# Experts and combine of a soft mixture layer written as one stage

## The diff under test

`experts` and `combine` become one function without a barrier between them. Six logit blocks of group 0 come before the experts' transposes and ten among the experts' matmuls; the sums of group 0 are spread there too. The bias is added by four more matmuls per block, from one load of the 64 x 256 biases in place of four loads that broadcast them. The largest value is taken per block from PSUM as it is kept, and the cutting of the results is split into four pieces inside group 1. From then on the sums and reciprocals of a group are taken near the end of that group's own logits and products, and `rsum` has two buffers. The logits have three PSUM banks in place of four, the order of ScalarE's turns is another, and the weights and the turned slots lie in buffers that combine uses later.

```diff
-def experts(nc, m, ps, tag, xacc, yt, ew, eb_in):
...
-def combine(nc, m, ps, tag, xlnT, phi, mct, yt, out):
...
+def experts_and_combine(nc, m, ps, tag, xlnT, phi, mct, yt, ew, eb_in, out):
+    W_RING = 4
     AHEAD = 10
-    TURNS = [("exp", b) for b in range(AHEAD - 4)]
-    for i in range(4):
-        TURNS += [("high", i), ("exp", AHEAD - 4 + i)]
+    EARLY = 6
+    TURNS = [("exp", 0), ("high", 0), ("exp", 1), ("exp", 2), ("high", 1), ("exp", 3), ("high", 2), ("exp", 4), ("high", 3),
+             ("exp", 5), ("exp", 6), ("high", 4), ("exp", 7), ("high", 5), ("exp", 8), ("exp", 9), ("high", 6), ("high", 7)]
     for b in range(AHEAD, EB):
-        TURNS += [("exp", b), ("high", 4 + 2 * (b - AHEAD)), ("high", 5 + 2 * (b - AHEAD))]
+        TURNS += [("exp", b), ("high", b - 2)]
+    TURNS += [("high", EB - 2), ("high", EB - 1)]
     NT = 3
+    LT_RING = 3
+    YC = 4
...
+        w = ct[1][:, :, :].rearrange("p (r j c) n -> p r j (c n)", r=W_RING, j=4).rearrange("p r j (c d) -> p r j c d", c=DC)
+        xT = yp[:, :, :, :].rearrange("p i e d -> p (i e d)").bitcast(F32).rearrange("p (c s) -> p c s", c=DC)
+        bias = sb("bias", [NE, D])
+        LT, SUM, Y = 0, 3, 4
...
         def groups(eng, run):
-            run(0, 0, True, False)
-            with eng.Fori(0, G // 2 - 1) as it:
-                run(2 * it + 1, 1, True, True)
-                run(2 * it + 2, 0, True, True)
-            run(G - 1, 1, True, True)
-            run(G, 0, False, True)
+            run(1, 1, True)
+            with eng.Fori(0, (G - 2) // 2) as it:
+                run(2 * it + 2, 0, True)
+                run(2 * it + 3, 1, True)
+            run(G, 0, False)
         @block.tensor
         def _(pe):
-            def run(g, parity, logits, products):
-                def logits_t(b):
-                    n = EB * g + b
-                    wait(pe, ct_exp, n - 3)
-                    o = ps[:, (LT + b % 4) * BANK:(LT + b % 4 + 1) * BANK]
-                    for i, (xp, pp, c) in enumerate(TERMS):
-                        pe.matmul(o, phi[:, pp, c, b * P:(b + 1) * P],
-                                  xlnT[:, xp:xp + 1, c, bass.ds(g * BANK, BANK)].rearrange("p a n -> p (a n)"),
-                                  start=(i == 0), stop=False)
-                    pe.matmul(o, m.sameneg[0:3 * PS, :], mct[0:3 * PS, bass.ds(g * BANK, BANK)],
-                              start=False, stop=True).then_inc(lt_ready, 1)
+            def logits_t(g, b):
+                n = EB * g + b
+                wait(pe, ct_exp, n - LT_RING + 1)
+                o = ps[:, (LT + b % LT_RING) * BANK:(LT + b % LT_RING + 1) * BANK]
+                for i, (xp, pp, c) in enumerate(TERMS):
+                    pe.matmul(o, phi[:, pp, c, b * P:(b + 1) * P],
+                              xlnT[:, xp:xp + 1, c, bass.ds(g * BANK, BANK)].rearrange("p a n -> p (a n)"),
+                              start=(i == 0), stop=False)
+                pe.matmul(o, m.sameneg[0:3 * PS, :], mct[0:3 * PS, bass.ds(g * BANK, BANK)],
+                          start=False, stop=True).then_inc(lt_ready, 1)
+            def total(g):
+                pe.wait_ge(added, (EB - 1) * (g + 1))
+                wait(pe, r_ready, 2 * g)
+                pe.matmul(ps[:, SUM * BANK:(SUM + 1) * BANK], m.same[:, :], csum[:, :],
+                          start=True, stop=True).then_inc(sum_ready, 1)
+            def turn(i):
+                bg, c = divmod(i, DC)
+                pe.wait_ge(tanh_done, bg + 1)
+                wait(pe, copied, i - 1)
+                for k in range(4):
+                    mm = pe.transpose(ps[:, (Y + i % 2) * BANK + k * P:(Y + i % 2) * BANK + (k + 1) * P],
+                                      yt[:, 4 * bg + k, c * P:(c + 1) * P], m.ident[:, :])
+                mm.then_inc(filled, 1)
+            def expert(b):
+                pe.wait_ge(w_loaded[b % W_RING], 64 * (b // W_RING + 1))
+                wait(pe, e_topped, b - 1)
+                at = (Y + 2 + b % 2) * BANK
+                for j in range(4):
+                    chosen = m.ident[0:NE, 4 * b + j:4 * b + j + 1].broadcast_to([NE, PS])
+                    pe.matmul(ps[32 * j:32 * j + 32, at:at + D], chosen, bias[:, :], start=True, stop=False)
+                for c in range(DC):
+                    for j in range(4):
+                        n0 = (4 * b + j) * PS
+                        mm = pe.matmul(ps[32 * j:32 * j + 32, at:at + D],
+                                       xT[:, c, n0:n0 + PS], w[:, b % W_RING, j, c, :], start=False, stop=(c == DC - 1))
+                mm.then_inc(e_ready, 1)
+            for b in range(EARLY):
+                logits_t(0, b)
+            turn(0)
+            turn(1)
+            pe.wait_ge(b_loaded, 16)
+            for b in range(EB):
+                if b % 4 == 0:
+                    pe.wait_ge(copied, DC * (b // 4 + 1))
+                expert(b)
+                if b < 3:
+                    turn(2 * b + 2)
+                    turn(2 * b + 3)
+                elif b + EARLY - 3 < EB:
+                    logits_t(0, b + EARLY - 3)
+                if b == EB - 3:
+                    total(0)
+            def run(g, parity, logits):
                 def product(i):
                     quarter, zt = divmod(i, 4)
                     if zt == 0:
                         pe.wait_ge(c_ready, EB * (g - 1) + 4 * quarter + 4)
+                        if isinstance(g, int) and g == 1:
+                            pe.wait_ge(y_low, quarter + 1)
+                        if quarter == 0:
+                            pe.wait_ge(x_added, g)
                     for kb in range(4 * quarter, 4 * quarter + 4):
                         for k, (cp, y) in enumerate(((0, 0), (0, 1), (1, 0))):
                             mm = pe.matmul(ps[:, (Y + zt) * BANK:(Y + zt) * BANK + D],
@@ -1291,43 +1269,63 @@
                     if i == EB - 1:
                         mm.then_inc(y_ready, 1)
-                def total():
-                    pe.wait_ge(y_cut, 2)
-                    pe.wait_ge(x_added, g)
-                    pe.wait_ge(added, (EB - 1) * g)
-                    pe.matmul(ps[:, SUM * BANK:(SUM + 1) * BANK], m.same[:, :], csum[:, :],
-                              start=True, stop=True).then_inc(sum_ready, 1)
                 if logits:
                     for b in range(AHEAD):
-                        logits_t(b)
-                        if b == 1 and products:
-                            total()
-                else:
-                    total()
-                if not products:
-                    scales.gather(pe, m, ps[:, GATHER * BANK:GATHER * BANK + P], y_chain, gathered)
+                        logits_t(g, b)
+                        if isinstance(g, int) and g == 1 and b == 0:
+                            pe.wait_ge(y_chain, 2)
+                            pe.matmul(ps[:, Y * BANK:Y * BANK + P], spread[:, :], m.ident[:, :], start=True, stop=True).then_inc(gathered, 1)
                 for i in range(EB):
-                    if products:
-                        product(i)
+                    product(i)
                     if logits and i + AHEAD < EB:
-                        logits_t(i + AHEAD)
+                        logits_t(g, i + AHEAD)
+                    if logits and i == EB - 5:
+                        total(g)
             groups(pe, run)
         @block.scalar
         def _(act):
-            def run(g, parity, logits, products):
+            def exp(g, parity, b):
+                act.wait_ge(lt_ready, EB * g + b + 1)
+                act.activation(ct[parity][:, b, :], ps[:, (LT + b % LT_RING) * BANK:(LT + b % LT_RING + 1) * BANK], ACT.Exp,
+                               scale=m.unscale[:, 0:1]).then_inc(ct_exp, 1)
+            for b in range(EARLY - 1):
+                exp(0, 0, b)
+            act.wait_ge(ve_done, 1)
+            act.activation(sdv[:, :], ve[:, :], ACT.Sqrt).then_inc(sd_done, 1)
+            for b in range(0, EB, 4):
+                act.wait_ge(x_normed, b + 4)
+                act.activation(yt[:, b:b + 4, :], yt[:, b:b + 4, :], ACT.Tanh).then_inc(tanh_done, 1)
+            for b in range(EARLY - 1, EB):
+                exp(0, 0, b)
+            def run(g, parity, logits):
+                first = isinstance(g, int) and g == 1
+                def make_high(b):
+                    act.wait_ge(normed, EB * (g - 1) + b + 1)
+                    act.copy(ctp[1 - parity][:, b, 0:BANK], norm[:, b % NT, :]).then_inc(high, 1)
+                def high_of_y(piece):
+                    at = piece * (EB // YC)
+                    act.wait_ge(y_chain, 8)
+                    act.activation(yp[:, 0, at:at + EB // YC, :], yt[:, at:at + EB // YC, :], ACT.Copy,
+                                   scale=scale[:, 0:1]).then_inc(y_high, 1)
+                if first:
+                    for b in range(NT):
+                        make_high(b)
+                    act.wait_ge(e_ready, EB)
```

(167 more changed lines are left out.)

## The program it belongs to

```python
logits = (jnp.einsum('tzd,ed->tze', x, phi_w) + phi_b).reshape(t, z, n, p)
D = jax.nn.softmax(logits, axis=3)                 # over the slots of one expert
C = jax.nn.softmax(logits, axis=2)                 # over the experts
X_tilde = jnp.einsum('tznp,tzd->npd', D, x)        # dispatch
X_tilde = jnp.clip(X_tilde, -33000.0, 65000.0)
mu = jnp.mean(X_tilde, axis=-1, keepdims=True)
var = jnp.mean(jnp.square(X_tilde - mu), axis=-1, keepdims=True)
X_tilde = jnp.tanh((X_tilde - mu) * jax.lax.rsqrt(var + LN_EPS))
Y_tilde = jnp.einsum('npd,ndH->npH', X_tilde, expert_w) + expert_b[:, None, :]   # experts
Y = jnp.einsum('tznp,npH->tzH', C, Y_tilde)        # combine
```

## Baseline

| | |
|---|---|
| median of 3 runs | 5019.5 us (5015.24 to 5023.99) |
| profiled execution | 5020.52 us, span 5018.8 us |
| TensorE busy (matmul) | 4491.1 us, 89% |
| VectorE busy | 4100.7 us, 82% |
| ScalarE busy | 3120.2 us, 62% |
| GpSimd busy | 1218.3 us, 24% |
| mean granted TensorE clock | 0.949 of full speed |

### One profiled run, no edit

One profiled execution on the slowest core, in us unless ns is written; L12 is line 12 of the kernel. 1 busy time (PEld: TensorE's weight loads), 2 busy tenths in 40 slices (PEclk: granted clock), 3 DMA queues, 4 the chain that ended last, 5 costly groups with the idle time before them and its releaser, 6 DMA issues. The chain is left out here.

```text
span 5018.8 us, 97312 instructions
## 1 busy us (share of the span) xinstructions
PE 4491.1 (89%) x40302; PEld 1983.9 (40%) x40302; DVE 4100.7 (82%) x4679; ACT 3120.2 (62%) x5855; POOL 1218.3 (24%) x1201
## 2 busy tenths in 40 slices
PE   5799999999997899689887999999999979987998
PEld 3322223222234566356552222232222346653655
DVE  5699998999885888477747999989998769874776
ACT  2377988889995444233334789988899944432333
POOL 2000001100003677244301000011000117763442
PEclk9899999999998899799988999999999989997999
DMA  4200000000000000500031000000000000004000
GB/s 151 74 16 7 2 16 13 14 14 2 2 2 21 1 1 1 151 1 0 0 84 57 20 2 3 20 9 14 14 2 2 2 20 1 1 9 144 9 13 13
DMA packets 77718, 116.34 MB, mean 23 GB/s; under 512 B 12485, under 2 KB 60741, under 8 KB 73029
## 3 DMA queue, kind: packets, MB, share of 16 engines
q1 hardware_dynamic: 72698, 104.02, 6.5%
q0 software_dynamic: 4608, 6.50, 0.8%
HBM read 77.77 MB, written 31.47 MB: 22 GB/s over the span
## 5 line engine op out<-in xcount | busy, mean ns | idle before, releaser
L879 DVE TENSOR_REDUCE a_att_mx<-ps 128x2 f32<-128x1024 f32 (+3 forms) x1152 | 1228.4, 1131 | 107.4 <-PE ps L732 81.8
L879 DVE TENSOR_REDUCE b_att_mx<-ps 128x2 f32<-128x1024 f32 (+3 forms) x1152 | 1228.1, 1131 | 103.2 <-PE ps L732 78.4
L836 ACT ACTIVATE a_att_pt<-ps 128x512 f32<-128x512 f32 (+3 forms) x2304 | 1147.1, 561 | 212.3 <-PE ps L768 182.5
L836 ACT ACTIVATE b_att_pt<-ps 128x512 f32<-128x512 f32 (+3 forms) x2304 | 1147.0, 561 | 205.4 <-PE ps L768 175.7
L787 PE MATMUL ps<-a_att_pt,a_v 128*17 128x256 f32 (+1 forms) x8704 | 672.2, 381 | 10.7 <-ACT a_att_osb L823 9.8
L787 PE MATMUL ps<-b_att_pt,b_v 128*17 128x256 f32 (+1 forms) x8704 | 669.8, 380 | 10.7 <-ACT b_att_osb L823 9.7
L768 PE MATMUL ps<-a_q,a_k 51*128 51x512 f16 (+3 forms) x1152 | 363.4, 370 | 0.3 <-ACT a_att_pt L836 0.2
L768 PE MATMUL ps<-b_q,b_k 51*128 51x512 f16 (+3 forms) x1152 | 360.6, 367 | 0.2 <-ACT b_att_pt L836 0.2
L713 POOL TENSOR_SCALAR_AFFINE_SELECT a_att_pt<-a_att_pt 128x512 f32<-128x512 f32 x128 | 81.3, 636 | 1125.0 <-ACT a_att_pt L836 1112.7
L713 POOL TENSOR_SCALAR_AFFINE_SELECT b_att_pt<-b_att_pt 128x512 f32<-128x512 f32 x128 | 81.3, 635 | 1119.7 <-ACT b_att_pt L836 1107.4
L768 PE MATMUL ps<-b_att_q,b_att_k 51*128 51x512 f16 (+3 forms) x1152 | 338.7, 365 | 1.1 <-ACT b_att_pt L836 0.6
(11 more groups left out here) (311 smaller groups left out, 7552.9 us busy)
## 6 DMA issues: line engine op xcount, KB each, us to landing
f_exp_w<-in_expert_w SPq DMA_DIRECT2D x64, 256.0 KB, 6.8
g_exp_w<-in_expert_w SPq DMA_DIRECT2D x64, 256.0 KB, 5.7
a_parts_q<-a_qkv_cut SPq DMA_DIRECT2D x24, 256.0 KB, 2.8
a_parts_k<-a_qkv_cut SPq DMA_DIRECT2D x24, 256.0 KB, 2.8
b_parts_q<-b_qkv_cut SPq DMA_DIRECT2D x24, 256.0 KB, 3.0
b_parts_k<-b_qkv_cut SPq DMA_DIRECT2D x24, 256.0 KB, 2.8
x<-in_x SPq DMA_DIRECT2D x1, 4096.0 KB, 21.9
out<-x SPq DMA_DIRECT2D x8, 512.0 KB
```

The lines of the kernel that those rows point to most:

```text
L836: act.activation(pt[:, s % PT_RING, i, 0:width], ps[:, at:at + width], ACT.Exp, scale=unscale).then_inc(pt_ready, 1)
L879: dve.tensor_reduce(mx[u % 2][:, h:h + 2, t, c], both, AX.X, ALU.max).then_inc(ring_read, 1)
```

## Measured

The kernel now needs 3.1% less time.

The changed kernel takes 4869.25 us (median of four executions) against 5021.74 us: ratio 0.9694, interval 0.9675 to 0.9713, about 152 us less. The forecast was 4881 us, range 4850 to 4930.

The account below looks back on a forecast made before the run. Two bounds, each twice in the program: TensorE's idle start and weight waits (40 us saved per layer), and each group's wait for sums, reciprocals and normalised blocks (29 us). 2 x (40 + 29) = 138 us, hence 4881 us, range 4850 to 4930.

Parts of the forecast that it names:

- The start saves about 40 us per layer: Start of the stretch, from dispatch's end: group 0's logits fill TensorE's idle time and weight waits, saving about 40 us per layer.
- The merged expert blocks are paced by the arrival of weights, 3.05 us each: Expert blocks merged with logits: the last ends 16 x 3.05 = 49 us after the first begins, at the arrival of weights.
- A period falls by 4.2 us, about 1.3 us of the old wait staying: Later groups: 4.2 us saved in each of six periods, 4 us in the last, about 29 us per layer.
- the whole gap of 5.5 us: Each group's 51.8 us period beyond TensorE's 46.3: 5.5 us waiting for sums, reciprocals and the first four normalised blocks.
- That gain comes from the reciprocals taken inside the group: Each later group: with reciprocals inside the group, the chain runs beside ten logit blocks, leaving about 1.3 us of wait.
- ScalarE's in-order turns: Groups, part of the strongest counter-case: the turns stall every group by the 5 us saved; about 5035 us, slower 0.04.
- Logits among the experts could leave TensorE at a low clock: Merged experts, part of the strongest counter-case: bound by TensorE at a low clock; about 5035 us, slower 0.04.

## Looking back

### Why the prediction was right in its sum and wrong in part of its causes

The main cause of the 152 us: TensorE had idled in two places, and both were filled. The kernel fell from 5021.7 to 4869.3 us because the first group's logits run before and among the experts (with them put after the experts the kernel took 50 us more), and because the period of the later groups shrank from 51.94 to 46.09 us (means of twelve). That second part needs two things at once: the sums and reciprocals inside the group, and a new order of ScalarE's turns. With only the sums put back the period was 50.24 us and the kernel took 55 us more; with only ScalarE's order put back the period was 51.65 us and the kernel took 77 us more. So the sums alone give 0.3 us and the order alone 1.7 us of the 5.9. Whether other parts that every run kept, such as the wait for x moved to the products or three logit banks in place of four, are needed as well was not tried.

Point by point:

- *The start saves about 40 us per layer.* Right: from the end of dispatch to the first product it takes 87.7 us in place of 125.3, 37.7 us less, of which 25 to 29 us were lost again when the logits came after the experts.
- *The merged expert blocks are paced by the arrival of weights, 3.05 us each.* Wrong, with little harm. They take 3.18 us and wait for no weights: TensorE sets the pace with 0.57 us of bias, 1.0 of experts and 1.6 of logits. Without the bias matmuls the first merged blocks took 2.62 us, then 2.96 us with waits for weights, so the two limits lie close; those matmuls cost 5 us per layer. 1 MB (2^20 bytes) in 2.96 us is 354 GB/s. The Trainium skill, page "DMA: Bandwidth & Descriptors", section "Specifications", gives about 358 GB/s as the limit of HBM for one core. The 354 GB/s lie just below it; that HBM is what set this pace, no run here shows.
- *A period falls by 4.2 us, about 1.3 us of the old wait staying.* The direction was right, the size too low: it fell by 5.9 us, to TensorE's own work, and nothing stayed. The forecast read the whole gap of 5.5 us as a wait. In one period before the change the first product waited 3.85 us for VectorE; then it and the logit block behind it took 4.51 us in place of 2.83, at a granted clock of 0.60 to 0.64. So about 1.7 us of the gap were the lower clock, and they went together with the wait. Six periods and the last group gave 38 to 41 us per layer, where 29 were forecast. This is the mis-sized term, and the reason why the time came out below the forecast; the start's shortfall of 2.3 us per layer and 6 us in stages that did not change went the other way.
- *That gain comes from the reciprocals taken inside the group.* This step failed. The forecast named ScalarE's in-order turns only as a danger. With the order of before, the chain of the first four blocks was not held up by the reciprocals alone: the first high part stands behind six exponentials, and these come at the pace of TensorE's logits. Already in the kernel before, the first high part started right behind the sixth exponential, about 1 us after its normalised block was ready. With only ScalarE's order put back the normalised block lay ready, VectorE idled 7.59 us for the high part, and the first product began 18.8 us into the group although the reciprocals had been ready before the group. That kernel, which has the forecast's cause without the new order, took 4946.7 us, outside the range: that the sum held was to this extent luck, since the change brought the new order too. With the new order the first product began after 15.15 us, the length of the ten logit blocks. Conversely, in the new order with late reciprocals the first high part waits 6.27 us for them, and the exponentials behind it then hold up TensorE's logit banks. The Trainium skill, page "PSUM — Partial Sum Buffer", section "Engine vs sequencer instructions", says that the queues of ScalarE, VectorE and GpSimd are strictly first in, first out. The trace agrees: with only ScalarE's order put back, a high part whose block was ready by 4654 us starts at 4660.93 us, behind the sixth exponential.
- *Logits among the experts could leave TensorE at a low clock.* It went the other way: over 65 us of this stage the granted clock was 0.92 in place of 0.55, with TensorE busy 60 us in place of 36, and a block's expert matmuls took 1.07 us in place of 1.93. With the logits put after the experts it was 0.71. So the merged work cost less than its durations in the trace before.
- *The rest.* With the sums, the first group's logits and ScalarE's order all put back, the kernel took 0.26% (0.16% to 0.37%) less than the kernel before, about 13 us. Its start is 7.5 us per layer shorter than the kernel before's (117.8 us in place of 125.3). How this divides between the missing barrier, the biases and the cutting in pieces was not tried.

The prices do not add: 55, 50 and 77 us for the parts put back singly make 182 us, together they cost 140. The sums and the order of turns stand in each other's way, and either one put back loses most of the gain in the period (4.2 us of 5.9 with the sums put back, 5.6 with the order).

### What to carry to other kernels

Before crediting a moved dependency, walk the whole chain to the waiting engine and ask, at each in-order engine, what stands in the queue ahead of the step: an input that is ready earlier is worth nothing behind six instructions paced by another engine. And when a stage waits for loads, work of the next stage put into its gaps can be cheaper than its rows before say, if the gaps had lowered the clock. A part put back singly prices what the change loses without it; only all four combinations of two parts (neither, each alone, both) show that they are worth something together.

### What the runs showed of the hardware

The granted clock went with TensorE's gaps, though not gap by gap. Over the same 65 us of the first layer it was 0.55 before the change, 0.71 with the first group's logits put after the experts, and 0.92 after the change. With the logits after the experts TensorE waited up to 1.7 us for weights; in 7 of the 16 blocks the expert matmuls took 1.93 us (the 1.2 GHz level: a granted clock of 0.50 from 2065.0 to 2066.9 us), in 7 others 1.07 us (the 2.4 GHz level: 1.00 from 2061.6 to 2062.6 us), and waits of 1.4 us stood before blocks of either kind.

A single wait cost more than its own length. With only ScalarE's order put back, the granted clock was 1.00 over the ten logit blocks before a wait of 3.52 us, and 0.50 over the six logit matmuls behind the product that had waited; these took 2.77 us in place of 1.46. The product and that logit block took 4.52 us in place of 2.83, so the wait cost about 1.7 us on top of its length.
